# One load of the adjacency matrix laid out in DRAM as two halves of its columns

**Profile.** How to read it: one execution, slowest core, us unless ns; L and a number is a source line. 1 busy time by engine, 2 the same in 40 slices (tenths; PEclk the granted TensorE clock), 3 DMA queues, 4 the chain that set the end, 5 groups by cost and what they waited for, 6 DMA issues and landing times.

```text
span 241.8 us, 3818 instructions; the slowest of 8 cores (239.1 to 241.8 us)
## 1 busy us (share of the span) xinstructions
PE 226.0 (93%) x1108; PEld 186.0 (77%) x1108; DVE 186.9 (77%) x205; ACT 162.1 (67%) x200; POOL 0.7 (0%) x6
## 2 busy tenths in 40 slices
PE   4589899999999999999999999999999999997991
PEld 3479777788777888888888888888888888787960
DVE  1358699678997898879788985996698986679914
ACT  3269486668876796679677783985486974568513
POOL 1000000000000000000000000000000000000000
PEclk9999999999999999999999999999999999999998
DMA  5999999999999999999999999999999999996001
GB/s 106 300 323 317 331 342 323 327 336 327 332 343 327 337 342 337 335 332 339 329 339 327 339 335 342 329 327 337 342 329 328 335 340 313 327 330 220 3 0 45
DMA packets 11395, 72.35 MB, mean 299 GB/s; under 512 B 1520, under 2 KB 1776, under 8 KB 3184
## 3 DMA queue, kind: packets, MB, share of 16 engines
q1 hardware_dynamic: 10944, 71.96, 90.0%
q10 hardware_dynamic: 432, 0.15, 0.2%
HBM read 71.84 MB, written 0.26 MB: 298 GB/s over the span
## 4 chain that ended last, share of the span: by engine, by line
PE 68%; DMA 20%; DVE 4%; ACT 3%; issue 2%; SPq 2%; DVEq 0%; ACTq 0%
DMA raw<-adj 20%; PE y_ps L524 19%; PE y_ps L520 18%; PE y_ps L521 18%; PE o_ps L562 3%; PE turn_ps L545 3%; PE o_ps L566 3%; PE o_ps L563 3%; DVE a_lo L440 2%; ACT a_hi L365 2%; PE yt_ps L555 1%; SPq L334 1%; SPq L333 1%; DVE stats L487 0%; DVE s_sb L457 0%
## 5 line engine op out<-in xcount | busy, mean ns | idle before, releaser
L440 DVE TENSOR_TENSOR a_lo<-raw,a_hi 128x1024 fp32r<-128x1024 f32 (+1 forms) x131 | 151.7, 1195 | 32.8 <-ACT a_hi L365 32.1
L365 ACT ACTIVATE a_hi<-raw 128x1024 fp32r<-128x1024 f32 (+1 forms) x131 | 129.5, 1032 | 44.2 <-DMA raw<-adj 41.0
L520 PE MATMUL y_ps<-a_hi,x_hi 128*128 128x512 f32 (+1 forms) x288 | 107.0, 377 | 5.8 <-ACT a_hi L365 5.8
L521 PE MATMUL y_ps<-a_hi,x_lo 128*128 128x512 f32 (+1 forms) x288 | 104.9, 370 | 0.0
L524 PE MATMUL y_ps<-a_lo,x_hi 128*128 128x512 f32 (+1 forms) x288 | 81.8, 373 | 0.7 <-DVE a_lo L440 0.3
L520 PEld LDWEIGHTS y_ps<-a_hi,x_hi 128*128 128x128 f32 x288 | 55.4, 192 | 16.6 <-issue 8.0
L521 PEld LDWEIGHTS y_ps<-a_hi,x_lo 128*128 128x128 f32 x288 | 55.6, 193 | 8.6
L524 PEld LDWEIGHTS y_ps<-a_lo,x_hi 128*128 128x128 f32 x288 | 51.1, 192 | 12.9 <-issue 4.7
L389 ACT ACTIVATE s_hi<-s_sb 128x512 fp32r<-128x512 f32 (+1 forms) x9 | 5.3, 585 | 18.3 <-DVE s_sb L457 18.3
L445 DVE TENSOR_TENSOR at_lo<-turn_ps,at_hi 128x512 fp32r<-128x512 f32 x22 | 15.0, 683 | 0.0
L562 PE MATMUL o_ps<-at_hi,s_hi 128*128 128x512 f32 x32 | 13.7, 429 | 0.0
(11 more groups left out here) (38 smaller groups left out, 57.0 us busy)
## 6 DMA issues: line engine op xcount, KB each, us to landing
raw<-adj SPq DMA_DIRECT2D x62, 1024.0 KB, 24.0
raw<-adj_turned SPq DMA_DIRECT2D x2, 1024.0 KB, 24.2
raw<-adj SPq DMA_DIRECT2D x2, 512.0 KB, 8.6
raw<-x SPq DMA_DIRECT2D x2, 512.0 KB, 14.7
raw<-adj SPq DMA_DIRECT2D x4, 256.0 KB, 23.2
raw<-x SPq DMA_DIRECT2D x1, 768.0 KB, 8.8
raw<-adj_turned SPq DMA_DIRECT2D x1, 512.0 KB, 22.1
raw<-x SPq DMA_DIRECT2D x1, 256.0 KB, 3.4
```

The lines of the kernel that those rows point to most:

```text
L365: act.activation(split_chunk(a_hi, c), raw_chunk(c), ACT.Copy).then_inc(a_hi_ready, 1)
L440: dve.tensor_tensor(split_chunk(a_lo, c), raw_chunk(c), split_chunk(a_hi, c).bitcast(F32), ALU.subtract).then_inc(a_lo_ready, 1)
L520: pe.matmul(y, x_hi[:, n], hi[:, columns], start=c == FIRST_CHUNK[b] and i == 0, stop=False)
L521: pe.matmul(y, x_lo[:, n], hi[:, columns], start=False, stop=False)
```

**Old kernel.**

| what | value |
|---|---|
| time, median of 3 runs (lowest to highest) | 240.63 us (240.6 to 240.88) |
| span of the profiled execution on its slowest core | 241.8 us (cores: 239.1 to 241.8) |
| TensorE (PE) busy | 226.0 us, 93% |
| VectorE (DVE) busy | 186.9 us, 77% |
| ScalarE (ACT) busy | 162.1 us, 67% |
| DMA packets, bytes, mean rate | 11395, 72.35 MB, 299 GB/s |

**Reference program.**

```python
def _L0_gnn_ref(x, evals, evecs, t):           # evecs is adj
    t_eff = jnp.clip(t[0], 1e-08, None)
    x_spec = jnp.einsum('nk,nc->kc', evecs, x)
    coefs = jnp.exp(-evals * t_eff)[:, None]
    out = jnp.einsum('nk,kc->nc', evecs, coefs * x_spec)
    return out
x = _layernorm(x + _L0_gnn_ref(x, L0_gnn_evals, adj, L0_gnn_t), axis=-1)
```

**Modification.** The rows of a whole load no longer lie in DRAM as 128 runs of 8 KB at a pitch of 8704 bytes. All 128 first halves (4 KB each, at a pitch of 4608 bytes) come first, and all 128 second halves behind them. It is still one transfer of 1 MB to the same place in `raw`, in the order partition, half, column. The pieces of the first and the last load, `x` and `adj_turned` keep their form. `LOAD` is 2048, `PAD` 128, `P` 128.

```diff
         def padded_piece(load, start, size):
 
+            if size == LOAD:
+
+                return adj[load, :P * (LOAD + 2 * PAD)].rearrange("(h p c) -> p h c", h=2, p=P)[:, :, :LOAD // 2]
             place = P * start + P * PAD * (start // size)
             return adj[load, place:place + P * (size + PAD)].rearrange("(p c) -> p c", p=P)[:, :size]
...
-                    sp.dma_start(raw[:, at % RAW, start:start + size], padded_piece(load, start, size)
-                                 ).then_inc(loaded(load, start)[0], 16)
+                    target = raw[:, at % RAW, start:start + size]
+                    if size == LOAD:
+                        target = target.rearrange("p (h c) -> p h c", h=2)
+                    sp.dma_start(target, padded_piece(load, start, size)).then_inc(loaded(load, start)[0], 16)
...
         for load, start, size in PIECE_TABLE:
+            if size == LOAD:
+                halves = pieces[load, :P * (LOAD + 2 * PAD)].reshape(2, P, LOAD // 2 + PAD)
+                halves[:, :, :LOAD // 2] = loads[load].reshape(P, 2, LOAD // 2).transpose(1, 0, 2)
+                continue
```

**Predicted.** The prediction took TensorE and the DMA engines as limits side by side, with the memory setting the load rate. It summed no terms: a rate that hardly changes, with a little lost, gave 241.0 us, range 238.6 to 247.5.

**After the run.** The kernel now needs 3.7% more time.

The kernel with the change takes 249.6 us (248.03 to 250.46), the kernel before 240.62 us beside it: a ratio of 1.037 [1.033, 1.041], 9 us slower.

What follows compares the result with a forecast made beforehand.

Steps and rivals of the forecast that it cites:

- That the rate would stay: Whole loads in mid-kernel: if the memory sets the 334 GB/s, doubling the packets leaves rate and time the same.
- That only the rate counts: Whole loads: 24.0 us under way, about eight deep, so a packet's own latency is hidden and only the rate counts.
- The case for slower: Whole loads: each packet costs an engine something, rate falls to 313 GB/s, 4 to 8 us at the end; chance 0.38.
- TensorE and the loads side by side: From 100 to 200 us two limits lie together: TensorE busy throughout, DMA engines 99% busy at 334 GB/s.
- a higher rate: Middle of the kernel: faster loads save at most TensorE's 5.8 us of waits, more likely about 1 us.
- The places in DRAM: Whole loads: new addresses may spread better over memory, raising the rate some per cent: about 239 us; chance of faster 0.29.

**Why the prediction was wrong.**

It held that the memory sets the rate of the loads, that twice the packets therefore cost nearly nothing, and gave 241.0 us in a range up to 247.5. The time was 249.6 us. The main cause is the number of packets, each of which costs its DMA engine 9 ns on top of its bytes. With a row every 9216 bytes in DRAM the kernel took 1.003 times as long as before when each row was one run of 8 KB, and 1.026 times when it was two runs of 4 KB. With DRAM untouched, and each 8 KB row only read as two runs of 4 KB, the ratio was 1.048. With 512 runs of 2 KB in place of the change's 256 of 4 KB it went from 1.037 to 1.070. At 9 ns the added packets of 62 loads are 4.5 of the 9.0 us, as an estimate; most of the rest goes with engines that drifted apart, and with the end of the kernel. How much a packet more costs in all depends on its place: about a third of the loss goes with the two regions of DRAM.

- **That the rate would stay, step that failed.** All sixteen DMA engines were busy at 334 GB/s, and that was read as the memory's limit. With runs of 4 KB they were as busy, at 330, and with 2 KB at 317; with 8 KB and at most six loads under way the rate is 337. The packets say why: the median one takes 84 ns with 2 KB, 159 with 4 KB and 309 with 8 KB, which is 75 ns for every 2 KB and 9 ns for each packet. The 128 packets more of a load are, as an estimate from these times, 128 x 9 ns / 16 engines = 0.07 us. From one load to the next the eighth of the sixteen engines to finish took 3.18 us, against 3.10 in the kernel before with six loads under way. With runs of 2 KB the same sum gives 0.22 us more, and 3.31 us were measured, 0.21 more. The trace of the kernel before had these times already, from the few short packets of its first and last loads. An engine that is busy all the time had shown that the engines might be the limit, not that they were not.

  The Trainium skill ("DMA: Bandwidth & Descriptors", Why small descriptors are slow) names a fixed cost of about 3 cycles per packet, with 32 bytes a cycle. By that, as an estimate from that page, 4 KB would lose 1.2% of the rate and 2 KB 3.4%; the traces have 1.2 to 2.1% and 5.1 to 5.9%, against 334 and 337 GB/s, so the direction agrees and the cost is larger here at 2 KB.

- **That only the rate counts, step that failed.** The prediction argued that eight loads under way hide a packet's latency. They do: the kernel before with a wait that allows only six loads under way took 1.001 times its time. What it left out is that a load has landed when the last of sixteen engines is through with its share. With the change the engines drift apart, from 3.5 us between first and last at 46 us to 10.2 us at 194 us on the slowest core, where before it went from 3.2 to 4.7. At 194 us the eighth engine is 1.1 us late and the last 6.0 us. The fast engines then have no work: a buffer that waits for the late load is freed at 200 us, and from 196 to 203 us the DMA share falls as low as 0.13. On the mean of the cores a load takes the eighth engine 3.18 us, against 3.10 with six loads under way, and the last engine 3.24, against 3.12. By that about two thirds of the loss are pace and one third is spread. Against the profiled execution of the kernel before itself, which took 241.8 us on its slowest core where that with six loads took 238.5, the pace is 0.04 of 0.09 us, so the shares are rough.

  That the sixteen engines finish independently, and that only the sixteenth rise says that all has landed, is what the Trainium skill states ("DMA: Bandwidth & Descriptors", Why a DMA increments its semaphore by 16 and not by 1). The trace agrees, with 7.3 us between the eighth and the last rise of the load that landed at 194 us.

- **The case for slower, mis-sized.** It was named, with 4 to 8 us: 13 us from a rate of 313 GB/s, less what the chunks split ahead would take up. The 313 came from a stretch of the start with mixed runs, and that stretch says little: after the change it shows 300 GB/s, and the four microseconds behind it 336. The rate fell less, to 330, which by the same sum is 2.4 us (4.1 against 337 GB/s). Yet the loss was 9.0 us, as the spread of the engines came on top, and nothing was taken up: the last transfer lands 5.2 us later on the slowest core and the span ends 7.1 us later. TensorE, which had less to do for a while at the end (busy 3.20 of 5 us), then also ran 5 us at a mean granted clock of 0.66, which is 1.7 us.

- **TensorE and the loads side by side, right.** TensorE was busy for all of 100 to 180 us in both, so it had no idle time to take up later loads. That a higher rate would have brought about 1 us stays untried.

- **The places in DRAM.** The prediction gave them the chance of a gain. With the halves of a row side by side the ratio was 1.026 [1.023, 1.028], with the change's two regions 1.037 [1.033, 1.041]: about a third of the loss goes with the place. A pitch of 9216 bytes with whole rows cost 0.3% [0.0, 0.6]. With the old addresses and two runs of 4 KB per row the ratio was 1.048, more than the change's, and why is open. So is why some places make the engines drift further apart. Which engine is the late one can't be read from these traces.

**What to carry to other kernels.**

Where the DMA engines are busy throughout, as here, count the packets, and do not cut a run that lies together. What a packet costs can be read before the change: take the times of single packets of different sizes, and see what is left when the bytes go to nothing (here 9 ns). Judge a load by its last engine, not by the mean rate: the rises of its semaphore show the spread, and a DMA share that runs down slowly rather than at once shows it in the windows. Here the consumer had no slack, and 0.12 us per load, times 62 loads, came back as a last transfer that landed 6.9 us later.

**What the runs showed of the hardware that was not expected.**

- Runs of 4 KB are not free against 8 KB: 330 GB/s against 334 to 337, and 317 at 2 KB, with all engines busy. Each packet takes 9 ns besides its bytes, whatever its size from 2 to 8 KB. The Trainium skill ("DMA: Bandwidth & Descriptors", Specifications) puts the smallest transfer for line rate at 512 B; in these runs the rate still falls between 8 KB and 2 KB, and the measurement decides.
- SyncE's issue of a load blocks: 0.44 us at the median with 128 runs, 2.3 us with 256, up to 6.5 us. It takes the place of the waits for split buffers. A smaller depth costs nothing by itself: the kernel before, held to six loads under way, took 1.001 times as long.
- With 4 KB runs the sixteen engines of the slowest core drift apart over some 55 loads by as much as three loads' time (10.2 us at the 56th transfer), and come together again once the queue has run dry (2.0 us at the 61st).
